# Attention of a fused graph and transformer kernel: key scores ahead of query scores in every step

### What is the reference?

```
q = (xa @ wq.T + bq).reshape(B, N, HEADS, HD).transpose(0, 2, 1, 3)
k = (xa @ wk.T + bk).reshape(B, N, HEADS, HD).transpose(0, 2, 1, 3)
v = (xa @ wv.T + bv).reshape(B, N, HEADS, HD).transpose(0, 2, 1, 3)
s = jax.nn.softmax(jnp.einsum('bhqd,bhkd->bhqk', q, k) / np.float32(np.sqrt(HD)), axis=-1)
o = jnp.einsum('bhqk,bhkd->bhqd', s, v)
```

### Which lines change?

In every step of a group the key scores two steps ahead are now issued ahead of the query scores. Before, that was so in the odd steps only; in the even steps the query scores came first. The order of the scores in a group goes from query, key, key, query to key, query, key, query. Instructions, data, banks and waits stay the same, and VectorE, ScalarE and GpSimd keep their programs.

```diff
                 for first in range(0, HP * STEPS, GROUP):
                     for n in range(first, first + GROUP):
-                        if n % 2 and n + 2 < HP * STEPS:
+                        if n + 2 < HP * STEPS:
                             key_scores(n + 2)
                         if n < (HP - 1) * STEPS:
                             query_scores(n // STEPS + 1, n % STEPS, u)
                             u += 1
-                        if n % 2 == 0 and n + 2 < HP * STEPS:
-                            key_scores(n + 2)
                     for n in range(first, first + GROUP):
                         mix_values(n)
```

### What did one profiled run look like?

The page is one execution under the profiler, slowest core; times in us unless marked ns, Lnnn a source line. Parts: engine busy times, 40 slices in busy tenths (PEclk is TensorE's granted clock), DMA queues, the critical chain, the costliest instruction groups (busy, mean ns, idle before and its releaser), DMA issues. The chain is left out here.

```text
span 2763.7 us, 35920 instructions
## 1 busy us (share of the span) xinstructions
PE 2559.4 (93%) x13746; PEld 1660.8 (60%) x13746; DVE 1097.1 (40%) x2329; ACT 587.9 (21%) x1113; POOL 447.4 (16%) x388
## 2 busy tenths in 40 slices
PE   5889989999999999998999989999999659999998
PEld 4676745555554444444555559657855448877886
DVE  7996041100265566553422249007622312222222
ACT  1322112111013333332310014103301112222222
POOL 0000000000016666674000000000000012222222
PEclk8999999999999999999999999999999779999999
DMA  2002020210000000103011121000003465234444
GB/s 81 2 2 58 12 56 27 69 32 25 0 1 1 1 1 1 35 1 85 0 35 40 69 63 26 9 0 12 18 1 115 152 241 182 91 97 173 176 180 154
DMA packets 55243, 160.61 MB, mean 58 GB/s; under 512 B 12808, under 2 KB 38915, under 8 KB 52067
## 3 DMA queue, kind: packets, MB, share of 16 engines
q1 hardware_dynamic: 44398, 94.80, 9.7%
q0 software_dynamic: 10720, 64.07, 8.0%
HBM read 124.97 MB, written 37.39 MB: 59 GB/s over the span
## 5 line engine op out<-in xcount | busy, mean ns | idle before, releaser
L608 PE MATMUL job_banks<-F,weights 128*128 128x417 f32 (+1 forms) x1020 | 362.6, 517 | 9.4 <-DVE F L1725 5.1
L608 PEld LDWEIGHTS job_banks<-F,weights 128*128 128x128 f32 x1020 | 194.3, 191 | 175.5 <-issue 172.6
L1786 DVE TENSOR_REDUCE R<-job_banks 125x1 f32<-125x417 f32 x360 | 194.1, 586 | 146.4 <-PE job_banks L930 145.8
L930 PE MATMUL job_banks<-R,F 64*125 64x417 f32 x720 | 167.9, 545 | 23.6 <-DVE R L1819 11.0
L794 PE MATMUL job_banks<-F,hstage 125*128 125x100 bf16 x2160 | 137.4, 218 | 29.8 <-DVE F L1644 21.4
L608 PE MATMUL job_banks<-R,F 125*128 125x417 f32 (+1 forms) x444 | 158.6, 512 | 1.8 <-ACT F L1215 1.2
L964 PE MATMUL job_banks<-F,R 64*125 64x417 f32 x720 | 157.5, 514 | 1.9 <-DVE R L1786 1.9
L1179 PEld LDWEIGHTS job_banks<-kstage,R 128*128 128x128 f32 x1344 | 154.2, 194 | 5.0 <-DVE kstage L2084 1.5
L1179 PE MATMUL job_banks<-kstage,R 128*128 128x128 f32 x1344 | 154.4, 277 | 1.1 <-DVE kstage L2084 1.1
L1083 PE MATMUL job_banks<-weights,F 128*125 128x192 f32 x800 | 146.3, 331 | 6.8 <-DMA TC<-in_gat_w 3.9
L1191 PE MATMUL job_banks<-R,weights 128*128 128x384 f32 x448 | 146.8, 486 | 0.0
(11 more groups left out here) (377 smaller groups left out, 3496.7 us busy)
## 6 DMA issues: line engine op xcount, KB each, us to landing
R<-in_down SPq DMA_DIRECT2D x4, 3072.0 KB, 12.0
R<-in_up SPq DMA_DIRECT2D x4, 3072.0 KB, 20.7
F<-in_down SPq DMA_DIRECT2D x4, 3072.0 KB, 11.3
F<-in_up SPq DMA_DIRECT2D x4, 3072.0 KB, 18.9
weights<-in_wqkv SPq DMA_DIRECT2D x12, 384.0 KB, 3.0
R<-in_gat_wt POOLq DMA_DIRECT2D x1, 4608.0 KB, 14.2
X<-in_x SPq DMA_DIRECT2D x1, 3750.0 KB
x_dram<-X POOLq DMA_DIRECT2D x1, 3750.0 KB, 20.2
```

What stands on the lines that cost most here:

```text
L608: mm = nc.tensor.matmul(jp[s][0:m, c, 0:n], lhs(s, k), rhs(k, at, n), start=(k == 0), stop=(k == kts - 1))
L930: nc.tensor.matmul(banks[0:TL, turn_bank(u, ahead) + h, 0:CW], f1[mine, hp, tok(t)], rk[mine, hp, EVEN[c]:EVEN[c] + CW], start=True, stop= ...
L1786: V.tensor_reduce(peaks[:, t, h, c:c + 1], banks[0:TL, bank + h, 0:CW], AX.X, ALU.max).then_inc(S["turn_used"], 1)
```

### How fast was the old version?

| | |
|---|---|
| median of 3 runs | 2768.98 us (2768.79 to 2769.5) |
| the profiled execution, its own time | 2765.53 us |
| its span in the profile | 2763.7 us |
| TensorE matmuls busy over the span | 2559.4 us (93%) |
| VectorE busy | 1097.1 us (40%) |
| ScalarE busy | 587.9 us (21%) |
| first and last query scores start at | 776.0 and 1218.4 us |
| first and last key scores start at | 811.9 and 1269.6 us |
| TensorE busy from 860 to 1010 us | 140.37 of 150.00 us, granted clock 1.00 |
| VectorE busy from 860 to 1010 us | 89.75 of 150.00 us |

### What did the forecast say?

The prediction took TensorE to bound the kernel where the change acts. A new wait of +43 us less 22 us of copy waits gave +21 us, so 2790 us, between 2767 and 2808.

### Did it help?

Run time went up by 0.7%.

The changed kernel takes 2787.4 us (2786.17 to 2789.41) against 2768.89 us before: ratio 1.007, 95% interval 1.0053 to 1.0088, slower by 18.5 us. The profiled execution took 2787.16 us with a span of 2785.3 us.

The account below looks back on a forecast made before the run.

Parts of the forecast that it names:

- What bounds the loop: Score groups of the loop: TensorE bounds; a plain group takes 4.91 us with no wait for VectorE between its matmuls.
- What goes: Query score after a turn of masses or peaks: nearly all 22.7 us of copy waits in 29 groups go, -22 us.
- What comes: Second query score of a group: waits for the second head's bank, 0.57 us in each of 75 groups, +43 us.
- second part: Second query score: beyond 0.42 us lateness, the second head's matmuls running alone cost up to 0.35 us more.
- The other side: Query scores: second head starts some 0.35 us late anyway, stall about 0.1 us a group, about 2755 us; faster: chance 0.13.

### Why was the prediction right: one wait taken away, a dearer one put in?

The main cause: a group on TensorE is two key scores and two query scores, each for two heads with a bank of their own, and then the mixes, which are the products with the values. With one key score instead of two between the query scores of a group, the second of them waits for VectorE to read the second head's bank. That costs 0.56 us in each of the 75 groups with query scores, 42 us in all. Against it stands a wait that went, that for VectorE's copies behind a turn of masses or peaks (an extra product at the end of 29 groups, in the banks of the query scores), some 24 us. The difference agrees with the measured 18.5 us (2768.89 to 2787.4 us, ratio 1.007, interval 1.0053 to 1.0088).

The whole loop bears this out. From one pair of mixes to the next, 45 plain groups went from 4.91 to 5.49 us on average, 15 with a turn of peaks from 6.04 to 5.79 us, and 14 with a turn of masses from 6.46 to 6.17 us. Added up this is 26.31 - 3.76 - 4.16 = +18.39 us.

**What bounds the loop.** The prediction said that TensorE does, and that a plain group of before has no wait for VectorE. With peak reductions of half the width the old order took 457.8 us from the first to the last key scores, and 457.7 us with full ones. Confirmed. This was the risky reading, since the trace of before names the reductions as what ended 0.65 us of idle weight loads at the first query score behind the mixes; with the shorter reductions the same 0.65 us stands there, and the row names no engine. Weight loads after the mixes (125 rows of the array) sit idle for 0.65 us ahead of products on 64 rows, in either order and with either width, as against 0.16 to 0.21 us between products of one kind. The Trainium skill, TensorEngine Tiling (Array Packing), Key Properties, says that a change of tiling mode drains TensorE; the rows agree with that, though no run took the switch away.

**What goes.** The prediction took 22 us for the copies, from 22.7 us of idle matmuls in 29 groups. After the change these waits are gone from the list. A group with a turn of masses took 1.55 us more than a plain one before (6.46 against 4.91 us) and 0.71 us more after (6.17 against 5.46 us); the gain is some 0.8 us a turn. With the new order kept only in the 29 groups behind a turn the kernel took 2760.72 us, 8.5 us faster than before: their copies hidden, some -24 us, and their own new waits paid, 29 x 0.56 = +16 us.

**What comes.** The prediction put the second head's bank 0.42 us late, added a part of up to 0.35 us because the second head's matmuls would run alone, and took 0.57 us a group. The trace shows 0.56 us. The lateness is as predicted, 0.41 us: the reductions end 1.99 us after the first query score starts, and the second would start 1.58 us after it. The prediction had 2.09 and 1.67 us, both too long by about 0.1 us, as it took them from a group in which the query score stands first behind the mixes; the difference is hardly touched by that.

The other 0.15 us is where a step of the prediction missed. It is not a cost of the second head running alone. From the weight load of the second head to the mixes it takes 16.42 - 15.52 = 0.90 us when the first head has run ahead, and 19.72 - 18.82 = 0.90 us when both heads wait: alone or together it is the same time. What the rows show in its place is 0.05 us from the end of the reduction to that weight load, and 0.10 us by which the 0.90 us exceed the 0.80 us from an undisturbed query score's first matmul to the mixes. An undisturbed query score has its weights loaded 0.18 us ahead of its matmuls (load at 1013.30 us, matmul at 1013.48 us in the changed kernel), behind the products before it. A wait holds the loads back too, and that lead is lost; that the 0.10 us come from it is argued, and no run took it apart. So the size of this term was right, but the reason for its second part was wrong, and that 0.15 of the "up to 0.35 us" were taken, without a reason given, was luck.

**That the wait is the cause.** The rival was that TensorE itself loses time when key and query scores take turns. With short reductions, which leave TensorE's instructions in the loop as they are, the new order was 14.5 us faster than the old one (2776.57 against 2791.07 us), where with full reductions it was 18.5 us slower. The rest of the gain, up to some 24 us, is missing because the short reductions, 0.66 us for two, still ended slightly late: a plain group took 5.10 us instead of 4.90.

**The other side.** The prediction named a way in which the time could have fallen to 2755 us: a second head that starts some 0.35 us behind the first in any case, so that its later release costs little. The 0.56 us a group speak against it, and so does the kernel in which both heads wait: holding back the first head as well would then have cost up to 0.35 us more a group, 26 us, and the time was 2788.15 us, as against 2787.4 us.

### What carries over to other kernels?

When one bank is handed to and fro between two engines, count what lies between two uses of it in each gap of the round, not in the mean: here the gaps were 2.55 us (two key scores) and 2.36 us (two mixes) against 2.09 us needed, and moving one product of 0.87 us out of the first gap made it too short while the second had time to spare. A product that is moved to hide a wait belongs only where that wait exists: done behind the turns alone, the same edit was a gain, 2760.72 us against 2769.23 us. Before idle time is put down to the engine that a row names, look whether the same idle time stands where that engine had long been done. And a wait in the middle of a product can hide in its busy time: in the slower kernel TensorE's matmuls were busy for 149.87 of 150.00 us in the loop, where it had been 140.37 us, as the waits that went were idle time and the new one is not.

### What did the runs show of the hardware that was not expected?

The prediction charged a second head that runs alone up to 0.35 us more, and letting the first of two heads start early saved nothing: two fp32 products on the two halves of the array's rows took 0.90 us from the weight load of the later one to the next kind of product, whether the first had started 0.46 us before or waited as well (2787.4 and 2788.15 us). The Trainium skill, TensorE: Matmul & The Clock Gate, The mechanism (in its part on row and column tiling), says that matmuls on different tiles of the array overlap and start and end in program order; the equal 0.90 us agrees with the overlap.
